# Expert outputs added to x in device memory by the scatters, with all eight experts' weights prepared ahead of the expert stage

## The edit

The output tensor in device memory gets 80 spare blocks of 128 rows behind the 32 that are returned. Unused slots get a zero weight and an id of their own among the spare rows, written by one more transfer at the start; `y_part` and its zeroing are gone. x is stored to the output during cross-attention and just behind it. The scatters of the weighted outputs go to the output with an addition; GpSimd waits for the stores before the first, for all scatters of the first choice before the first of the second, and for the last ones at the end. Loading back, adding and storing after the experts are gone. The weights of experts 4 to 7 are prepared ahead of the stage, over seven PSUM banks. VectorE copies the ids and weights of the lists in place of GpSimd. The outputs of the first four units are formed one unit earlier.

```diff
+WEIGHT_BANKS = 7
+AHEAD = 4
+def outputs_after(n):
+    return [m for m in (n - 1, n - 2) if m >= 0 and (m == n - 1) == (m < AHEAD)]
...
 @block.sync
-            for k in range(TOPK):
-                sp.dma_start(y_part[k].rearrange("(p j) d -> p j d", p=P),
-                             blank[:, 0:D].bitcast(F32).unsqueeze(1).to_broadcast([P, NB, D])).then_inc(y_zeroed, 16)
+            sp.wait_ge(slots_blank, 16)
+            sp.dma_start(slots.rearrange("(p j) w -> p j w", p=P)[:, :, D:ROW], spare_ids[:, :, :].bitcast(F32)).then_inc(slots_blank, 16)
+            def store(c):
+                sp.wait_ge(ca_residual, CB * c + CB)
+                sp.dma_start(out_r[:, CB * c:CB * c + CB, :], x_all[:, CB * c:CB * c + CB, :]).then_inc(stored, 16)
...
+                if b >= 8 and b % CB == 0:
+                    store((b - 8) // CB)
...
-                if l == NE + 5:
-                    wait_sent(2 * NE - 1)
-                    load_output(0)
...
-            wait_sent(UNITS_OF_ROWS - 1)
-            load_output(1)
-            for c in range(NC):
-                sp.wait_ge(y_added, NC + c + 1)
-                sp.dma_start(out_r[:, CB * c:CB * c + CB, :], x_all[:, CB * c:CB * c + CB, :]).then_inc(stored, 16)
...
 @block.gpsimd
-            for l in range(3):
-                keep_meta(l)
+            def all_sent(last):
+                for n in range(last - YB + 1, last + 1):
+                    pool.wait_ge(y_sent[n % YB], rows_sent(n))
+            pool.wait_ge(stored, 16 * NC)
             for n in range(UNITS_OF_ROWS):
                 l, c, e, k, first, tiles = unit_of(n)
+                if n == UNITS_OF_ROWS // TOPK:
+                    all_sent(n - 1)
                 pool.wait_ge(meta_taken, 2 * l + 2)
                 pool.wait_ge(y_ready, n + 1)
                 for j in range(tiles):
-                    nc.gpsimd.indirect_dma_start(y_part[k], bass.IndirectOffsetOnAxis(ap=slot_ids[:, l, first + j:first + j + 1], axis=0),
-                                                 y_sb[:, n % YB, j, :], None, bounds_check=TOKENS - 1,
-                                                 oob_is_err=False).then_inc(y_sent[n % YB], 16)
-                if c == 0 and l + 3 < LISTS:
-                    keep_meta(l + 3)
+                    nc.gpsimd.indirect_dma_start(out_rows, bass.IndirectOffsetOnAxis(ap=slot_ids[:, l, first + j:first + j + 1], axis=0),
+                                                 y_sb[:, n % YB, j, :], None, bounds_check=TOKENS + SLOTS - 1,
+                                                 compute_op=ALU.add).then_inc(y_sent[n % YB], 16)
+            all_sent(UNITS_OF_ROWS - 1)
...
 @block.vector
-            for e in range(4):
+            for e in range(NE):
                 split_weights(e, 0)
                 split_weights(e, 1)
             take_rows(0)
+            for l in range(3):
+                keep_meta(l)
...
-                if l + 4 < NE:
-                    split_weights(l + 4, c)
-                if n >= 2:
-                    weigh_output(n - 2)
+                for m in outputs_after(n):
+                    weigh_output(m)
...
+                if c == 1 and l + 3 < LISTS:
+                    keep_meta(l + 3)
...
 @block.tensor
-            transpose_weights(3, 0)
-            transpose_weights(3, 1)
+            pe.wait_ge(ca_normalised, NB)
+            for e in range(3, NE):
+                transpose_weights(e, 0)
+                transpose_weights(e, 1)
...
-                if l + 4 < NE:
-                    transpose_weights(l + 4, c)
-                if n >= 2:
-                    down(n - 2)
+                for m in outputs_after(n):
+                    down(m)
```

More of the change, by code:

```diff
@@ L66 @@
 MASKED = -3.0e38
-def weight_banks(e):
-    return ((0, 1), (2, 3), (4, 5), (0, 1))[e] if e < 4 else (5, 5)
+WEIGHT_BANKS = 7
+AHEAD = 4
+def outputs_after(n):
+    return [m for m in (n - 1, n - 2) if m >= 0 and (m == n - 1) == (m < AHEAD)]
 def routed(b, lag):
@@ L194, in build @@
         blank = sb("blank", [P, ROW], I32)
+        spare_ids = sb("spare_ids", [P, SLOTS // P, 2], I32)
         rev_i = sb("rev_i", [P, NE], I32)
@@ L274, in build @@
             "p (a j d) -> p a j d", a=YB, j=3)
-        y_in = raw_gu
         bv_wide = probsT[:, 0:2, :].rearrange("p a q -> p (a q)")
@@ L284, in build @@
         slots = nc.dram_tensor("slots", (SLOTS, ROW), F32).ap()
-        y_part = [nc.dram_tensor(f"y_part{k}", (TOKENS, D), F32).ap() for k in range(TOPK)]
+        out_rows = out.rearrange("b t d -> (b t) d")
         alone = sem("alone")
@@ L305, in build @@
         weights_transposed = sem("weights_transposed"); weights_split = sem("weights_split")
-        blank_ready = sem("blank_ready"); slots_blank = sem("slots_blank"); y_zeroed = sem("y_zeroed")
+        blank_ready = sem("blank_ready"); slots_blank = sem("slots_blank")
         sa_stats = sem("sa_stats"); sa_mean_var = sem("sa_mean_var"); sa_var_eps = sem("sa_var_eps")
@@ L352, in build @@
         y_sent = [sem(f"y_sent{i}") for i in range(YB)]
-        y_loaded = [sem(f"y_loaded{i}") for i in range(NC)]; y_added = sem("y_added")
         stored = sem("stored")
         block = es.enter_context(nc.Block())
-        out_r = out.rearrange("b t d -> t b d")
+        out_r = out[0:NB, :, :].rearrange("b t d -> t b d")
         def bcast(ap, n):
@@ L406, in _ @@
                          down_proj_w.rearrange("e d h -> d e h")).then_inc(raw_experts_loaded, 16)
[L409 to L415, removed]
-                for c in range(NC):
-                    if k > 0:
-                        sp.wait_ge(y_added, c + 1)
-                    sp.dma_start(y_in[:, CB * c:CB * c + CB, :], yr[:, CB * c:CB * c + CB, :]).then_inc(y_loaded[c], 16)
+            for c in range((NB - 10) // CB + 1, NC):
+                store(c)
             sp.wait_ge(rows_scattered, 16 * NB * TOPK)
@@ L574, in cross_attention @@
                         pool.wait_ge(ff_x_split, m + 1)
-                        pool.wait_ge(slots_blank, 16)
+                        pool.wait_ge(slots_blank, 16 * 2)
                         nc.gpsimd.indirect_dma_start(slots, bass.IndirectOffsetOnAxis(ap=slot[:, m, k:k + 1], axis=0),
@@ L583, in prepare @@
                 nc.gpsimd.memset(padded[:, :, :, :], 0.0)
-                nc.gpsimd.memset(blank[:, 0:D], 0).then_inc(blank_ready, 1)
-                nc.gpsimd.memset(blank[:, D:ROW], NOWHERE).then_inc(blank_ready, 1)
+                nc.gpsimd.memset(blank[:, :], 0).then_inc(blank_ready, 1)
+                nc.gpsimd.iota(spare_ids[:, :, :], pattern=[[1, SLOTS // P], [0, 2]], base=TOKENS,
+                               channel_multiplier=SLOTS // P).then_inc(blank_ready, 1)
                 nc.gpsimd.iota(row_ids, pattern=[[P, NB]], base=0, channel_multiplier=1).then_inc(blank_ready, 1)
@@ L735, in take_weights @@
             def take_weights(e, part):
-                bank = ps[weight_banks(e)[part]]
+                bank = ps[(2 * e + part) % WEIGHT_BANKS]
                 tiles = (slice(0, 2 * HT), slice(2 * HT, 3 * HT))[part]
@@ L749, in _ @@
                 take_weights(e, 1)
-            take_weights(3, 0)
-            take_weights(3, 1)
+            for e in range(3, NE):
+                take_weights(e, 0)
+                take_weights(e, 1)
             nc.scalar.activation(idle[:, :], neg_half[:, :], ACT.Silu)
@@ L773, in _ @@
                     take_rows(l + 1)
-                if l + 4 < NE:
-                    take_weights(l + 4, c)
                 act.wait_ge(hidden_ready, HT * n + HT)
@@ L1110, in take_rows, with keep_meta @@
                     "p (a q) -> p a q", a=2)).then_inc(xg_taken, 1)
+            def keep_meta(l):
+                k = l // NE
+                dve.wait_ge(rows_loaded[l % 3], 16 * (l // 3 + 1))
+                nc.vector.tensor_copy(slot_ids[:, l, :], rows_in[:, l % 3, :, ROW - 1 - k].bitcast(I32)).then_inc(meta_taken, 1)
+                nc.vector.tensor_copy(slot_weights[:, l, :], rows_in[:, l % 3, :, k * (ROW - 1)]).then_inc(meta_taken, 1)
             def weigh_output(n):
@@ L1152, in _ @@
                                         ALU.subtract).then_inc(hidden_split, 1)
-                if 0 <= n - 2 * NE - 7 < NC:
-                    add_output(0, n - 2 * NE - 7)
+                if c == 1 and l + 3 < LISTS:
+                    keep_meta(l + 3)
             weigh_output(UNITS_OF_ROWS - 2)
             weigh_output(UNITS_OF_ROWS - 1)
[L1157 to L1162, removed]
         @block.tensor
@@ L1346, in transpose_weights @@
             def transpose_weights(e, part):
-                bank = ps[weight_banks(e)[part]]
-                if e >= 3:
-                    pe.wait_ge(weights_split, 2 if e == 3 else 2 * e + part)
+                bank = ps[(2 * e + part) % WEIGHT_BANKS]
+                if 2 * e + part >= WEIGHT_BANKS:
+                    pe.wait_ge(weights_split, 2 * e + part - WEIGHT_BANKS + 1)
                 if part == 0:
@@ L1485, in transpose_rows @@
```

(8 more changed lines are left out.)

## The program it belongs to

```python
x = x + self_attention(layernorm(x))
x = x + cross_attention(layernorm(x), ctx)
xf = layernorm(x).reshape(T, D)                      # T = 4096, D = 128
top_p, top_i = top_k(softmax(xf @ gate_w.T), 2)
w = top_p / (sum(top_p) + 1e-9)
oh = one_hot(top_i, 8)
rank = cumsum(oh, axis=0) - 1
keep = sum(rank * oh, -1) < 640                      # capacity 1.25 * T / 8, for each choice by itself
comb = einsum('tk,tke->te', w * keep, oh)
for e in range(8):                                   # hidden size 256
    y = (silu(xf @ gate_proj_w[e].T) * (xf @ up_proj_w[e].T)) @ down_proj_w[e].T
    out = out + comb[:, e:e + 1] * y
x = x + out
```

## The kernel as it stood

| | |
|---|---|
| time, median of 3 | 1030.61 us |
| the profiled execution: its own time | 1033.1 us |
| its span | 1031.3 us |
| PE busy | 878.6 us (85%) |
| DVE busy | 760.0 us (74%) |
| ACT busy | 603.1 us (58%) |
| POOL busy | 531.0 us (51%) |
| chain that ended last: DVE, PE, issue | 47%, 30%, 12% |
| POOL's scatters to y_part, busy | 83.5 us, 80 of them |

### One profiled run, no edit

One profiled execution on the slowest core, in us unless ns is written; L12 is line 12 of the kernel. 1 busy time (PEld: TensorE's weight loads), 2 busy tenths in 40 slices (PEclk: granted clock), 3 DMA queues, 4 the chain that ended last, 5 costly groups with the idle time before them and its releaser, 6 DMA issues.

```text
span 1031.3 us, 29635 instructions
## 1 busy us (share of the span) xinstructions
PE 878.6 (85%) x11543; PEld 691.5 (67%) x11543; DVE 760.0 (74%) x1899; ACT 603.1 (58%) x1391; POOL 531.0 (51%) x909
## 2 busy tenths in 40 slices
PE   5899999999999999879888888888888884699660
PEld 4688888888888888657666666666666663487550
DVE  5888888888888888757777778778778766587562
ACT  2566666666666666636666666666666652476330
POOL 5444444444444444523444574574574656288772
PEclk9999999999999999979999999999999986799895
DMA  9980000000000000000000010010010400233516
GB/s 214 148 201 2 2 2 2 2 2 2 2 2 3 2 2 2 7 11 13 12 13 12 20 33 14 23 33 13 22 33 17 135 23 27 79 87 90 156 41 177
DMA packets 54494, 43.28 MB, mean 42 GB/s; under 512 B 10003, under 2 KB 48202, under 8 KB 54356
## 3 DMA queue, kind: packets, MB, share of 16 engines
q1 hardware_dynamic: 49408, 32.94, 14.2%
q0 software_dynamic: 4608, 8.30, 2.6%
q10 hardware_dynamic: 340, 0.14, 0.1%
HBM read 21.46 MB, written 21.12 MB: 41 GB/s over the span
## 4 chain that ended last, share of the span: by engine, by line
DVE 47%; PE 30%; issue 12%; POOL 5%; DMA 2%; ACT 2%; SPq 0%; POOLq 0%; DVEq 0%; ACTq 0%
PE ps L1168 27%; DVE nmax L1029 10%; DVE nmax L792 7%; DVE rsum L799 5%; POOL y_part L616 4%; DVE zT L825 4%; DVE kT L842 3%; DVE raw_gu L837 2%; DVE kT L929 2%; DVE q_part L929 2%; DVE rinv L802 1%; DVE xT L809 1%; DMA raw_gu<-y_part 1%; DVE bst L1055 1%; DMA w_qkv<-in_L_attn_W_v 1%
## 5 line engine op out<-in xcount | busy, mean ns | idle before, releaser
L1029 DVE TENSOR_REDUCE nmax<-ps 128x2 f32<-128x512 f32 x256 | 163.7, 682 | 36.5 <-PE ps L1168 35.6
L724 ACT ACTIVATE probsT<-ps 128x512 f32<-128x512 f32 x256 | 139.5, 601 | 57.6 <-PE ps L1168 55.4
L651 ACT ACTIVATE probs<-ps,nmax 128x128 f32<-128x128 f32 x512 | 142.8, 382 | 10.7 <-DVE nmax L792 10.7
L1168 PE MATMUL ps<-probsT,va 128*32 128x128 f32 x2048 | 139.2, 278 | 5.2 <-ACT zT L729 5.2
L485 POOL TENSOR_TENSOR probs<-probs,rinv 128x512 f32<-128x512 f32 x128 | 133.1, 1040 | 17.9 <-DVE rinv L802 17.9
L645 ACT COPY probsT<-ps 128x512 f32<-128x512 f32 x128 | 75.2, 587 | 100.6 <-PE ps L1219 100.5
L1168 PEld LDWEIGHTS ps<-probsT,va 128*32 128x32 f32 x2048 | 104.8, 111 | 23.4 <-issue 16.2
L792 DVE TENSOR_REDUCE nmax<-ps 128x4 f32<-128x512 f32 x128 | 83.4, 672 | 38.8 <-PE ps L1168 38.7
L1168 PE MATMUL ps<-xT_hi,w 128*128 128x128 f16 x1024 | 98.7, 222 | 5.4 <-DVE raw_gu L837 3.3
L616 POOL DMA_INDIRECT y_part<-wo_all,slot_ids x80 | 83.5, 1044 | 35.8 <-issue 20.8
L1168 PE MATMUL ps<-xT_lo,w 128*128 128x128 f16 x512 | 91.3, 222 | 0.0
(11 more groups left out here) (222 smaller groups left out, 2211.5 us busy)
## 6 DMA issues: line engine op xcount, KB each, us to landing
slots<-blank SPq DMA_DIRECT2D x1, 5200.0 KB, 46.4
w<-slots SPq DMA_DIRECT2D x16, 325.0 KB, 3.0
y_part<-blank SPq DMA_DIRECT2D x2, 2048.0 KB, 33.1
ctx_row<-in_ctx SPq DMA_DIRECT2D x32, 128.0 KB, 2.0
raw_gu<-y_part SPq DMA_DIRECT2D x16, 256.0 KB, 5.2
out_x<-x_all SPq DMA_DIRECT2D x8, 256.0 KB, 4.2
y_part<-wo_all,slot_ids POOLq DMA_INDIRECT x80
slots<-rows,slot POOLq DMA_INDIRECT x64
```

The source lines that it names most:

```text
L651: last = nc.scalar.activation(probs[:, u, i * P:(i + 1) * P], ps[u][:, i * P:(i + 1) * P], ACT.Exp, bias=nmax[:, u, i:i + 1])
L724: last = nc.scalar.activation(probsT[:, 2 * (t % 2) + a, :], ps[2 + a][:, :], ACT.Exp)
L1029: last = nc.vector.reduce_max(nmax2[:, b % 2, t:t + 2, l + a], ps[a][:, :].rearrange("p (t k) -> p t k", t=2), AX_X, negate=True)
L1168: return nc.tensor.matmul(o, l, r, start=start, stop=stop, **kw)
```

## Expected

The prediction took GpSimd, issuing 80 output scatters in a row, to set the end. It summed 1030.6 - 16.3 - 7.6 - 3 + 3 + 2 = 1009 us, between 1000 and 1036.

## Measured

Run time went up by 2.6%.

The changed kernel takes 1057.33 us, the median of 9 runs (1054.15 to 1063.06), against 1032.4 us for the kernel before, timed beside it (10 runs). The ratio is 1.0256, 95% interval 1.0231 to 1.0281: slower by some 25 us.

A forecast was written before the change was run, and what follows sets the result against it.

The forecast's parts named there:

- GpSimd bounds the stage: Expert stage: GpSimd's 80 scatters of 128 rows set the end; TensorE runs out of work some twelve microseconds before the last.
- 80 scatters need 104.3 us: GpSimd's output scatters: 1044 ns each, 83.5 us, plus 20.8 us of its own issue, whatever the other engines do.
- The way to the other side: Output scatters: adding reads the destination and may need more descriptors; 0.35 us more each, 28 us, 1037 us; slower 0.19.
- The tail of 16.3 us behind the last landing falls away: End of kernel: load back, adds and stores, from the last landing at about 1015 to 1031.3, are removed, 16.3 us.
- The copies of 7.6 us leave GpSimd: GpSimd's path in the expert stage: copies of ids and weights, 4.6 + 3.0 = 7.6 us, go to VectorE.
- One wait half way, for the first choice's scatters to land, costs about 3 us: GpSimd, half way through the output scatters: one added wait for the first choice's scatters to land, about 3 us.
- The last landing takes 2 us longer: End of the scatters: the last landing is an addition, say 2 us longer than the plain 2.18 us.
- Scatters start about 3 us sooner: Start of output scatters: the first four units' outputs, given one unit earlier, start them about 3 us sooner.
- Preparing experts 4 to 7 ahead of the stage costs nothing much: Ahead of the expert stage: four more experts' splits end near 885, before gathered rows reach TensorE at 885.7; no real cost.

## Afterwards

### Why the prediction was wrong

The prediction was 1009 us, within 1000 to 1036, with a chance of 0.77 for faster. The kernel took 1057.33 us against 1032.4. The main cause is that a scatter that adds takes GpSimd 1547 ns where a plain one took 974 (medians), on the path that sets the end. With the addition alone put into the kernel before, its scatters took 1541 ns and it was 42.5 us slower; with the addition alone taken out of the changed kernel they took 981 ns and it ran in 1026.48 us, 0.9928 of the kernel before.

- **GpSimd bounds the stage: right.** 80 scatters in a row set the end, before and after (TensorE's last matmul ended 14.3 us ahead of the last scatter's start in the kernel before, where the prediction had some twelve). That is why half a microsecond in each counted in full: 80 x (1557 - 1044) ns = 41 us, and the stretch from the first to the last scatter grew by 38.4 us.
- **80 scatters need 104.3 us: the step that failed.** It took the plain scatter's 1044 ns for the adding one. The sum gave the addition 2 us, in the last landing only; its price lies in the issuing, 80 times. The way to the other side was named, with 0.35 us for each and 1037 us, which lay beyond the range that was given; its mechanism was right, measured 0.51 us in the mean, and no row of the kernel before bore on it. It should have had more than a chance of one in five. The Trainium skill ("DMA: Bandwidth & Descriptors", section "SWDGE vs HWDGE vs iDMA") says that adding transfers can be issued from GpSimd only and that software there computes the descriptors. It gives no price for an addition. The traces agree as far as they go: each adding scatter leaves in 144 packets, a plain one in 32, and a fixed time on GpSimd goes with it. That GpSimd spends the time writing what those packets need is argued from the counts; no run separates it.
- **The tail of 16.3 us behind the last landing falls away: the mechanism right, the size wrong.** From the last scatter's start to the end it was 18.5 us, and it is 8.4 us, 10.1 less. Load, adds and stores are gone, but the sum let the program end with the landing, at about 1015, and passed over the DRAIN that closes GpSimd's program. In the kernel before it ran until 1020.4 beneath the loads and adds; behind it stood 10.9 us, close to the 10.1 that were won. In the changed kernel it holds the last 4.6 us alone, with the addition left out 6.6 us. Why it takes so long was not tested.
- **The copies of 7.6 us leave GpSimd: right.** The growth of 38.4 us adds up with it: 41.0 for the scatters, 2.1 of issue and 2.3 of waits more, 7.6 less for the copies, 37.8 in all. With the addition left out it was given back: the stretch from first to last scatter took 110.4 us, against 111.2. Busy time and issue came to 103.6 us, close to the 104.3 of the sum, and the rest were waits: 3.49 us at the half, others behind VectorE's copies and weighing.
- **One wait half way, for the first choice's scatters to land, costs about 3 us: right.** It took 2.84 us.
- **The last landing takes 2 us longer: about 1 us.** The adding scatters landed after 3.3 us in the median; the last plain one took 2.18.
- **Scatters start about 3 us sooner: in part.** From the first gathered rows on TensorE to the first scatter it went from 15.9 to 10.8 us. What the earlier outputs and what the lighter stage did of that was not separated. It was lost again, since the rows came 5.2 us later.
- **Preparing experts 4 to 7 ahead of the stage costs nothing much: right.** Their last split ended at 889.9, and the rows came at 890.98, released by their own load.
- **Not in the sum at all: the new transfer of ids at the start.** Its 10,240 pieces of eight bytes took 18.0 us to land, and TensorE stood still for 5.01 us in that time. With that transfer left out, together with the sending of unused slots, the stop was gone and the gathered rows came 5.2 us earlier; but the scatters then took 3.6 us longer, and the time stayed (1058.69 us). The transfer is small in bytes (80 KB) and was passed over. How it stops TensorE was not shown; a block of instructions that came late in that time is a candidate.
- **What the sum would have missed without the addition.** Less its 2 us for the addition it gives 1007 us; with the addition left out the kernel took 1026.48. By the profiled executions the tail shrank by 9.2 us and not 16.3, the first scatter started 2.6 us later and not 3 earlier, and the stretch between first and last shrank by 0.8 us, where 7.6 - 3 = 4.6 were forecast. So the addition is the larger part of the miss, and not all of it.

### What to carry to other kernels

Where one engine issues a long row of transfers and sets the end, price the new form of transfer before anything else: 0.57 us on each of 80 outweighed a whole tail of loads, adds and stores. A form that the trace before doesn't hold has no price there, and then the range has to reach as far as the guess can err. Count the pieces of a transfer and not its bytes, also far from the stage that is changed, and read the end of the span, instructions that don't count as busy among them, to see what is left there when the last work is taken away.

### What the runs showed of the hardware

- An adding scatter of 128 rows of 512 bytes takes GpSimd 1540 to 1547 ns at least, in three kernels, against 966 to 977 ns for a plain one in two; 144 packets (one of 512 bytes for each row, and 16 of 4) against 32 (16 of 4096 bytes and 16 of 4 where no row is skipped). Its landing was not the trouble: 3.3 us in the median.
- It made no difference to the median whether rows out of range were skipped: 1547 ns in both cases, and 13568 packets in both, though the bytes fell from 9.43 to 8.31 MB. A skipped row left a packet of 8 bytes.
- A transfer of 80 KB in pieces of eight bytes took 18.0 us, and TensorE lost 5.0 us while it ran.
- The DRAIN that closes GpSimd's program ended 5 to 8 us behind the end of its last scatter in all five kernels. In the two that load, add and store afterwards it lies beneath that work; in the three that end on the scatters it takes 4.6, 4.6 and 6.6 us at the end of the span.
